# A graph network in three layers: clears of a counts buffer moved by a layer, a PSUM bank for the last chunk, and other groups at the end

**Profiler page.** One profiled execution on the slowest core, in us unless ns is written; L12 is line 12 of the kernel. 1 busy time (PEld: TensorE's weight loads), 2 busy tenths in 40 slices (PEclk: granted clock), 3 DMA queues, 4 the chain that ended last, 5 costly groups with the idle time before them and its releaser, 6 DMA issues.

```text
span 945.6 us, 15927 instructions
## 1 busy us (share of the span) xinstructions
PE 701.6 (74%) x3934; PEld 493.1 (52%) x3934; DVE 653.0 (69%) x2311; ACT 507.7 (54%) x1334; POOL 671.6 (71%) x710
## 2 busy tenths in 40 slices
PE   4477667677687987589776766756768878888995
PEld 1366455454565665475553544544556646554553
DVE  7876666778978868535866768678886434345886
ACT  9379898988878653474543367342442111133222
POOL 6677777777777777737777777777777777717771
PEclk9985787899989997889977678885798777799998
DMA  6122222222222223611211542222222222219951
GB/s 184 49 52 53 59 59 59 54 63 59 60 65 63 65 70 90 212 43 50 54 51 54 177 116 58 57 56 58 58 62 67 62 59 62 62 32 242 248 132 50
DMA packets 79594, 76.32 MB, mean 81 GB/s; under 512 B 45243, under 2 KB 67438, under 8 KB 79502
## 3 DMA queue, kind: packets, MB, share of 16 engines
q0 software_dynamic: 23552, 48.31, 19.8%
q1 hardware_dynamic: 55662, 26.53, 11.2%
q10 hardware_dynamic: 288, 0.40, 0.1%
HBM read 61.29 MB, written 13.90 MB: 80 GB/s over the span
## 4 chain that ended last, share of the span: by engine, by line
PE 33%; DVE 20%; ACT 18%; issue 12%; POOL 9%; DMA 3%; DVEq 3%; ACTq 0%; POOLq 0%
POOL msg L473 8%; DVE counts L892 7%; PE ps L1200 6%; ACT away L515 5%; PE ps L1376 5%; ACT hot_src L518 5%; PE ps L1282 4%; ACT scratch L524 4%; DVE sel L754 3%; PE ps L1205 3%; DVEq L830 3%; PE ps L1216 3%; DVE hot_dst L855 2%; DMA msg<-h_rows,src_i 2%; PE ps L1280 2%
## 5 line engine op out<-in xcount | busy, mean ns | idle before, releaser
L473 POOL DMA_INDIRECT msg<-h_rows,src_i x323 | 306.7, 950 | 113.6 <-issue 90.5
L473 POOL DMA_INDIRECT msg<-in_x_rows,src_i x323 | 307.2, 951 | 103.9 <-issue 91.4
L1200 PE MATMUL ps<-sel,msg 128*128 128x96 f32 x1292 | 286.9, 314 | 35.9 <-DMA msg<-h_rows,src_i 24.4
L1200 PEld LDWEIGHTS ps<-sel,msg 128*128 128x128 f32 x1292 | 239.6, 231 | 103.8 <-issue 79.9
L892 DVE TENSOR_TENSOR counts<-ps,counts 128x300 f32 (+16 forms) x368 | 175.8, 478 | 110.9 <-issue 58.4
L754 DVE TENSOR_SCALAR sel<-iota,key,w 128x96 f32<-128x96 f32 x646 | 211.9, 353 | 18.4 <-PE ps L1200 5.2
L1205 PE MATMUL ps<-zeros 128*128 128x256 bf16 x646 | 203.6, 315 | 8.8 <-issue 6.5
L515 ACT ACTIVATE away<-iota,srcmod 128x128 f16<-128x128 f16 x407 | 162.5, 399 | 78.9 <-PE ps L1216 46.3
L1216 PE MATMUL ps<-hot_dst,hot_src 128*128 128x300 bf16 (+16 forms) x339 | 112.9, 333 | 59.8 <-DVE counts L892 51.7
L518 ACT ACTIVATE hot_src<-away 128x128 bf16<-128x128 f16 x407 | 125.9, 309 | 12.9
L855 DVE TENSOR_SCALAR hot_dst<-iota,ckey 128x300 bf16<-128x300 f16 (+16 forms) x339 | 109.5, 323 | 0.4
(11 more groups left out here) (175 smaller groups left out, 647.3 us busy)
## 6 DMA issues: line engine op xcount, KB each, us to landing
counts_dram<-counts SPq DMA_DIRECT2D x2, 4000.0 KB, 16.1
counts<-counts_dram SPq DMA_DIRECT2D x10, 800.0 KB, 9.6
msg<-in_x_rows,src_i POOLq DMA_INDIRECT x323, 2.5
msg<-h_rows,src_i POOLq DMA_INDIRECT x323, 2.5
y_rows<-hot_all SPq DMA_DIRECT2D x25, 96.5 KB
nodes_t<-in_x SPq DMA_DIRECT2D x25, 64.0 KB
h_rows<-h_nm SPq DMA_DIRECT2D x25, 64.0 KB
out_y<-h_nm SPq DMA_DIRECT2D x24, 64.0 KB
```

Source lines behind the costliest of these rows:

```text
L473: pool.indirect_dma_start(msg[:, step % MSGS, :], None, rows, bass.IndirectOffsetOnAxis(src_i[:, t:t + 1], 0))\
L1200: T.matmul(ps[:, bass.ds(column, COLS)], msg[:, step % MSGS, :], sel[:, step % SELS, :], start=False, stop=False, skip_group_check=True).t ...
```

**Starting point.**

| what | value |
|---|---|
| time, median of 3 runs | 948.06 us (946.63 to 949.17) |
| profiled execution, its own time | 947.38 us |
| its span | 945.6 us |
| TensorE busy | 701.6 us (74%) |
| GpSimd busy | 671.6 us (71%) |
| VectorE busy | 653.0 us (69%) |
| ScalarE busy | 507.7 us (54%) |
| chain that ended last | PE 33%, DVE 20%, ACT 18%, issue 12%, POOL 9% |

**Computes.**

```python
edge_index = jnp.stack([src, dst])
x = _layernorm(x + _L0_gnn_ref(x, edge_index, edge_type_4, edge_weight, W1, root1, b1, W2, root2, b2))
x = _layernorm(x + _L1_gnn_ref(x, src, dst, W, b))

def _rgcn_conv(x, src, dst, edge_type, edge_weight, W, root, bias):   # twice in _L0, relu between
    xj = x[src]
    for r in range(4):
        m = m + (edge_type == r)[:, None] * (xj @ W[r])
    return segment_sum(m * edge_weight[:, None], dst) + x @ root + bias

def _L1_gnn_ref(node_feat, src, dst, W, b):
    edge_feat = concatenate([node_feat[src], node_feat[dst]]) @ W + b
    return sigmoid(segment_sum(edge_feat, dst)) + softplus(node_feat)
```

**Modification.** The ten clears of region 2 move from step 295 on (the end of layer 1) to step GAP + 4 = 327 on (the start of layer 2). For the last chunk, 24, the turn of the normalized rows and its products of layer 3's weights use bank 3 in place of bank 5, the bank of all the others; its turn no longer waits for the split of chunk 23, and both chunks of the last window are turned at the same step. The early products of layer 3 are put at other steps. The groups of layer 3 go from five of five chunks to four of five, one of three and one of two, and the last chunk is stored by ScalarE's queue.

```diff
--- before.py
+++ after.py
@@ -49,6 +49,7 @@
 DENSE3 = [c for k in ORDER3 for c in range(k * (REGION // P), min((k + 1) * (REGION // P), COLD))]
 RESIDENT = COLD - KEPT * REGION // P
 GROUP3 = 5
+GROUPS3 = [(0, 5), (5, 5), (10, 5), (15, 5), (20, 3), (23, 2)]
 COLD_SLOTS, COLD_HOTS, COLD_LEAD = 15, 18, 14
 COLD_FROM, COLD_EVERY = 46, 6
 LAG = REGION // P + 2
@@ -67,8 +68,8 @@
 AFTER = 12
 LATE_BLOCKS = 21
 NODE_RING = 3
-EARLY3 = {TILES: [(0, 0, 6)], TILES + 2: [(0, 6, 12)], TILES + 3: [(0, 12, 16)], TILES + 5: [(0, 16, LATE_BLOCKS)],
-          TILES + 7: [(1, 0, 6)], TILES + 8: [(1, 6, 12)], TILES + 9: [(1, 12, LATE_BLOCKS)]}
+EARLY3 = {TILES: [(0, 0, 6)], TILES + 3: [(0, 6, 13)], TILES + 7: [(0, 13, 15)], TILES + 8: [(0, 15, LATE_BLOCKS), (1, 0, 10)],
+          TILES + 9: [(1, 10, LATE_BLOCKS)]}
 PASS = 5
 PASSES = BLOCKS // PASS
 
@@ -208,8 +209,8 @@
 assert START + 20 + 8 * CLEAR_PARTS < COUNT_STEPS[FIRST[1]]
 for k in range(2, REGIONS):
     for n in range(CLEAR_PARTS):
-        CLEAR_AT[COUNT_STEPS[END[k - 2] - 1] + 16 + CLEAR_EVERY * n] = k, n
-    assert COUNT_STEPS[END[k - 2] - 1] + 16 + CLEAR_EVERY * (CLEAR_PARTS - 1) + 2 < COUNT_STEPS[FIRST[k]]
+        CLEAR_AT[max(COUNT_STEPS[END[k - 2] - 1] + 16, GAP + 4) + CLEAR_EVERY * n] = k, n
+    assert max(CLEAR_AT) + 2 < COUNT_STEPS[FIRST[k]]
 assert len(CLEAR_AT) == CLEAR_PARTS * (REGIONS - 1)
 
 
@@ -330,7 +331,12 @@
         HOT_SUM = bank(4)[:, 0:HOT_COLS]
         TURN_H = bank(4)[:, 0:P]
         TURN = bank(5)[:, 0:P]
-        YV = bank(5)[:, P:P + 2 * FEAT]
+
+        def turn_of(c):
+            return bank(3 if c == BLOCKS - 1 else 5)[:, 0:P]
+
+        def yv_of(c):
+            return bank(3 if c == BLOCKS - 1 else 5)[:, P:P + 2 * FEAT]
 
         s_ld_src, s_ld_dst, s_ld_e = sem("s_ld_src"), sem("s_ld_dst"), sem("s_ld_e")
         s_ld_w1, s_ld_w, s_ld_x = sem("s_ld_w1"), sem("s_ld_w"), sem("s_ld_x")
@@ -455,7 +461,7 @@
                 while stored + GROUP3 + 2 <= END3.index(DENSE3[m - RESIDENT]):
                     store_chunk(stored)
                     stored += 1
-            for n in range(stored, BLOCKS):
+            for n in range(stored, BLOCKS - 1):
                 store_chunk(n)
             sp.wait_ge(s_out, 16 * BLOCKS)
 
@@ -560,13 +566,13 @@
                 act.wait_ge(s_x2turn, c + 1)
                 if c >= 2:
                     act.wait_ge(s_yv, c - 1)
-                S.copy(x2_t[:, c % 2, :], TURN).then_inc(s_x2t, 1)
+                S.copy(x2_t[:, c % 2, :], turn_of(c)).then_inc(s_x2t, 1)
 
             def first_part(c):
 
                 act.wait_ge(s_yv, c + 1)
-                S.copy(v_nm[:, c, :], YV[:, FEAT:2 * FEAT])
-                S.copy(yall[:, c, 0:FEAT], YV[:, 0:FEAT]).then_inc(s_high, 1)
+                S.copy(v_nm[:, c, :], yv_of(c)[:, FEAT:2 * FEAT])
+                S.copy(yall[:, c, 0:FEAT], yv_of(c)[:, 0:FEAT]).then_inc(s_high, 1)
 
             act.wait_ge(s_hot_keys, 1)
             act.wait_ge(s_bias, 1)
@@ -594,7 +600,7 @@
                                 hidden_turned(c)
                             if layer == 1 and t == CLOSE[j] + 6:
                                 deviation(c)
-                            if layer == 1 and t == CLOSE[j] + 8 + n:
+                            if layer == 1 and t == CLOSE[j] + 8:
                                 turned(c)
                             if layer == 1 and t == CLOSE[j] + 9 + n:
                                 first_part(c)
@@ -610,11 +616,15 @@
                 if n >= 2:
                     act.wait_ge(s_stat2, n - 1)
                 S.activation(sig[:, n % 2, :], agg[:, n % 2, :], ACT.Sigmoid).then_inc(s_sig, 1)
-                if n % GROUP3 == GROUP3 - 1:
-                    lo = n - GROUP3 + 1
+                for lo in [lo for lo, many in GROUPS3 if lo + many == n + 1]:
                     act.wait_ge(s_stat2, n + 1)
                     S.activation(rstd[:, lo:n + 1], mv[:, lo:n + 1, 1], ACT.Sqrt, bias=eps[:, 0:1])\
                         .then_inc(s_std2, 1)
+
+            c = END3[BLOCKS - 1]
+            live = min(P, N_NODES - c * P)
+            act.wait_ge(s_fin, BLOCKS)
+            act.dma_start(out[c * P:c * P + live, :], h_nm[0:live, c, :]).then_inc(s_out, 16)
 
             act.wait_ge(s_ok, 1)
             good = act.value_load(ok_i[0:1, 0:1], min_val=0, max_val=1)
@@ -931,8 +941,9 @@
             def split(c):
 
                 dve.wait_ge(s_high, c + 1)
+                dve.wait_ge(s_y, c + 1)
                 high, middle, low = (yall[:, c, n * FEAT:(n + 1) * FEAT] for n in range(3))
-                link(V.tensor_tensor(rest[:, :], YV[:, 0:FEAT], high, ALU.subtract))
+                link(V.tensor_tensor(rest[:, :], yv_of(c)[:, 0:FEAT], high, ALU.subtract))
                 link(V.tensor_copy(middle, rest[:, :]))
                 V.tensor_tensor(low, rest[:, :], middle, ALU.subtract).then_inc(s_y, 1)
 
@@ -1108,10 +1119,10 @@
                 statistics(c, n, s_stat2)
 
             def normalize_group(g):
-                lo = GROUP3 * g
+                lo, many = GROUPS3[g]
                 dve.wait_ge(s_std2, g + 1)
-                link(V.reciprocal(rstd[:, lo:lo + GROUP3], rstd[:, lo:lo + GROUP3]))
-                for n in range(lo, lo + GROUP3):
+                link(V.reciprocal(rstd[:, lo:lo + many], rstd[:, lo:lo + many]))
+                for n in range(lo, lo + many):
                     c = END3[n]
                     V.tensor_scalar(h_nm[:, c, :], h_nm[:, c, :], mv[:, n, 0:1], rstd[:, n:n + 1],
                                     ALU.subtract, ALU.mult).then_inc(s_fin, 1)
@@ -1122,8 +1133,8 @@
                     weighted(n)
                 if 1 <= n <= BLOCKS:
                     finish(n - 1)
-                if n > GROUP3 and n % GROUP3 == 1:
-                    normalize_group(n // GROUP3 - 1)
+                for g in [g for g, (lo, many) in enumerate(GROUPS3) if lo + many == n - 1]:
+                    normalize_group(g)
 
             dve.wait_ge(s_cmm, len(JOB_LIST))
             made, n = 0, 0
@@ -1296,14 +1307,14 @@
 
             def turn_x2(c):
                 pe.wait_ge(s_x2, c + 1)
-                if c:
+                if c < BLOCKS - 1:
                     pe.wait_ge(s_y, c + 1)
-                T.transpose(TURN, h_nm[:, c, :], ident[:, :]).then_inc(s_x2turn, 1)
+                T.transpose(turn_of(c), h_nm[:, c, :], ident[:, :]).then_inc(s_x2turn, 1)
 
             def source_and_destination(c):
                 pe.wait_ge(s_x2t, c + 1)
-                T.matmul(YV, x2_t[:, c % 2, :], wtb[:, :, :].rearrange("p a f -> p (a f)"), start=True, stop=False)
-                T.matmul(YV[:, FEAT:2 * FEAT], ones3[:, :], bias3[:, 2, :], start=False, stop=True)\
+                T.matmul(yv_of(c), x2_t[:, c % 2, :], wtb[:, :, :].rearrange("p a f -> p (a f)"), start=True, stop=False)
+                T.matmul(yv_of(c)[:, FEAT:2 * FEAT], ones3[:, :], bias3[:, 2, :], start=False, stop=True)\
                     .then_inc(s_yv, 1)
 
             pe.wait_ge(s_ld_w1, 32)
@@ -1346,9 +1357,9 @@
                     for n, c in enumerate(CHUNKS[j]):
                         if layer == 1 and t == CLOSE[j] - 5 + 2 * n:
                             turn_hidden(c)
-                        if layer == 1 and t == CLOSE[j] + 7 + n:
+                        if layer == 1 and t == CLOSE[j] + 7:
                             turn_x2(c)
-                        if layer == 1 and t == CLOSE[j] + 8 + n:
+                        if layer == 1 and t == CLOSE[j] + 8:
                             source_and_destination(c)
 
             def bank3(c):
```

**Outcome.** About level: a run takes 0.37% less time than it did.

The changed kernel takes 943.82 us (median of 8 runs, 941.91 to 945.66), the kernel before 947.91 us beside it (8 runs, 946.63 to 949.17): 4.1 us less by the medians. The ratio of the two is estimated from all runs as 0.9963, that is 3.5 us less, with a 95% interval of 0.9952 to 0.9974, that is 2.5 to 4.5 us less.

A forecast was written before the change was run, and what follows sets the result against it. The prediction took GpSimd as the pacing engine at the change of layers, its gathers resuming only once the last hidden rows are stored. It summed 948.06 - 5 (clears) - 2.5 (bank) = 940.5 us, range 936.5 to 944.8 us.

The forecast's parts named there:

- this term: End of layer 2: a bank of its own for the last chunk, new order of early products included, gives 2.5 us.
- TensorE fills layer 3: Layer 3: rows and gathers come about 3 us earlier, and most of it lasts; 2.5 us counted.
- the first term: Change from layer 1 to 2: products' weight loads waited 5.7 us for copies behind clears; moving the clears takes 5 us off.
- a floor lies near: Change from layer 1 to 2: the last gather must land and be summed, multiplied and stored; no size given.
- the clears cost nothing in layer 2: Layer 2: the ten clears land where GpSimd leads by several tiles and ScalarE has room; counted as nothing.
- The way to a slower kernel that was feared: Layer 2: clears delay one-hot rows, GpSimd stalls and both table switches show; about 952 us, chance of slower 0.03.
- the end is neutral: Very end: smaller last groups, an added table switch and the last store beside the others, together counted as nothing.
- The switches of the table: Very end: a third group so late adds a switch of ScalarE's table between the last sigmoids, 1.28 us each way.
- the shorter scaling: Very end: the group of five costs 1.37 us in scaling; two rows would take 0.55 us.
- The store by ScalarE: Very end: the last store goes out beside the others; counted as nothing.

**Why the prediction was wrong in size, point by point.**

The prediction was 940.5 us (936.5 to 944.8): 5 us less from the clears, 2.5 us less from the bank, nothing from the rest. The time came out at 943.82 us, in the direction forecast and near the upper end of the range, but 4.1 us less (3.5 us by the ratio of all runs) is only about half of the 7.5 us.

**The main cause of the measured gain is the bank of its own for the last chunk, with the early products moved out of the way of its turn.** With these two alone the kernel took 943.82 us, 3.6 us less than the one before beside it, and GpSimd's idle time before layer 3 fell from 19.27 to 16.46 us. The prediction had this term at 2.5 us, and its reason, that TensorE fills layer 3 and so keeps what its start gains, held: from the first gather of layer 3 to the end of the last matmul was 83.95 us before and 83.90 us with these two. Of the 2.8 us in the trace the bank alone gives 2.1 us; by medians it gave 1.55 us less with the early products at their old steps, so the split between the two is not sharp.

**The step that failed is the first term: that 5.7 us of waits for the copies of sums, with clears ahead of them, would give 5 us.** With the clears moved alone the kernel took 946.03 us, 1.35 us less. The size was wrong, not the direction, and the traces show where the 5.7 us went. They were counted from 395 to 425 us, but 2.7 us of them lie before layer 1's last gather at 410.65 us, where gathers start every 1.25 us all the same. Of the 3.0 us behind it 1.1 us stay when the clears are gone, because a wait for a copy has two parts: what the clear adds, and the copy's own place in a ring in which TensorE sums tiles, VectorE adds the shared columns, ScalarE copies and TensorE multiplies. Only the first part goes away with the clear. The three rounds of that ring took 11.68 us with clears and 9.95 us without, 1.7 us, and from there to the first gather of layer 2 it was 5.77 us either way. The bound could have been read before: from 411 to 425 us TensorE was busy for 11.41 of the 14.0 us, so no more than 2.6 us was to be had there. In the prediction's own window, 395 to 425 us, it was idle for 5.5 us, which would have let the 5 us pass; the stretch has to begin where the gathers stop. The prediction did say that a floor lies near, the last gather with what follows it, but put no number on it; it is the 11.4 us that TensorE needs to sum and multiply.

**That the clears cost nothing in layer 2 was right.** From the first to the last gather of layer 2 it was 403.94 us before and 403.97 us after; over all eight kernels it was 403.7 to 405.2 us with the clears there and 403.9 to 405.5 us without. GpSimd paces that layer with a gather each 1.25 us, and in the changed kernel its gathers start 1.24 to 1.29 us apart while the ten clears run, from 447 to 474 us. The way to a slower kernel that was feared, GpSimd standing for the clears, did not come about. Its price of about 952 us does not follow from its own terms either: ten clears of up to 1.9 us and two switches of 1.28 us, less 7.5 us, would be up to 962 us.

**That the end is neutral was wrong: in the traces it costs 1.9 us.** From the end of the last matmul to the end of the span it was 10.24 us with bank and clears alone, and 12.19 us with the regrouping and the store added. The switches of the table and the shorter scaling were both named, but taken to cancel. The shorter scaling saves 0.77 us (0.60 us for two rows, where 0.55 was expected); against it VectorE waits for a table (0.96 us) and has the scaling of the group of three (0.86 us) ahead of the last chunk, and the regrouping costs 1.1 us net. That a switch is 1.28 us in the trace agrees with the Trainium skill, "ScalarE: Activation LUTs", section "What ACT_TABLE_LOAD costs", which has 1283 ns for the load; the further 1380 ns of drain that it adds to a switch is not seen here, as the sigmoid starts at 935.14 us behind a load from 933.85 us. The store by ScalarE, which was to go out beside the others, made the part after VectorE's last instruction 0.8 us longer (4.22 and 4.30 us in two kernels, 3.44 to 3.69 us in six without it). The Trainium skill, "DMA: Bandwidth & Descriptors", section "Issuing engines are not separate DMA queues", says that stores started from several engines save only the time it takes to start them; here not even that shortened the end.

By the traces the terms are -1.7 us (clears), -2.8 us (bank and steps), -0.4 us (layer 3, which was 83.5 to 84.2 us long in the eight traces, and for which no cause was looked for) and +1.9 us (the end), together -3.0 us, within the measured 2.5 to 4.5 us. Without the two edits at the end the kernel took 942.44 us, 4.9 us less than before, as the first three add up to; that they meet so closely is partly luck, as layer 2 alone differs by up to 1.8 us between traces.

What stays open: that the end's edits cost time rests on traces of single executions, in which the parts of the end repeat within 0.3 us. The medians point the same way but are less sharp: with the end as it was 942.44 us (4.9 us less than the kernel before beside it), with the regrouping alone 942.81 us, with the store alone 943.18 us, with both 943.82 us (4.1 us less), and the intervals overlap. What in the store by ScalarE's queue delays the end of the program was not found.

**What to carry to other kernels.**

A wait says who came last, not what taking that away is worth: before pricing it, count the busy time of the engine that waits in that stretch, since its idle time is the most that can be gained, and begin the stretch where the engine that paces the stage stops. Where two chunks go one after the other through one PSUM buffer at the end of a stage, and the next stage is full, a second buffer for the last gives most of the gap (here 2.1 to 2.8 of 3.4 us), and fill-in work in front of the chain's next step takes part of it back. Smaller last groups pay only if the instruction that begins each group is cheap: here the one group more brought a change of ScalarE's table on each side, 1.28 us each.

**What was not expected of the hardware.**

Some parts repeat from one kernel to another to hundredths of a microsecond: the last three copies of layer 1 spanned 8.23, 8.22 and 8.23 us in the three kernels with clears there and 7.11 or 7.12 us in the five without, while whole executions of one kernel lay 3.8 us apart (941.91 to 945.66 us). And a single store of 64 KB moved from SyncE's queue to that of ScalarE, started no later than SyncE's own last one (936.11 us, with SyncE's last at 936.4 us), let the span go on for 4.22 us after VectorE's last instruction; without it that was 3.45 us in the kernel that differs by the store alone, and 3.69 us at the most.
